# Order of the two heads' transposes and the side jobs in TensorE's stream of a fused decoder layer

## The chip, the cores and the metric

One core of one Trainium2 chip runs the whole program. The metric is the device time of one execution in microseconds (us), from runs whose median, lowest and highest value are given below; one execution more was recorded by the profiler, and every row of a trace comes from that one. Five engines work side by side and meet through semaphores: TensorE (PE; its weight loads are listed as PEld), VectorE (DVE), ScalarE (ACT), GpSimd (POOL) and the DMA queue of SyncE (SP).

## The reference

The input is x (8 sequences of 512 tokens, width 256) and a context of the same shape. Three sublayers follow each other, each added to its input and layer-normed:

- linear attention with 16 heads of 16 columns (q and k through elu + 1, then q (kᵀv), then a projection);
- causal cross attention of x on the context with 16 heads of 64 columns: projections of inputs rounded to 8 bits, softmax(q kᵀ / 8), times v, output projection;
- a mixture of 8 experts with 512 hidden columns, two experts a token, with silu gating.

## The kernel before, in words

The attention part works through the 8 sequences in *rounds*; the experts follow it. A round is the cross attention of one sequence, cut into 64 *units*: 8 pairs of heads, 4 tiles of 128 query rows, 2 heads. Unit u belongs to pair of heads u // 8, to the query tile ORDER[u // 2 % 4] with ORDER = (3, 0, 2, 1), and to head u % 2 of its pair (`unit`, L84). The mask is causal, so that query tile t has only t + 1 blocks of 128 keys: the four couples of units in a pair of heads have 4, 1, 3 and 2 blocks each. Below, "pair u" is the couple of units u and u + 1 with u even (both heads, one query tile), and T(u) are the transposes of unit u.

A unit goes through five engines. TensorE makes its scores (`scores`, L590) in one of three banks of PSUM; VectorE takes them to SBUF with mask and row minimum (`row_min`, L984); ScalarE makes the exponentials and their sum (`exps`, L780); VectorE inverts the sum (`row_inv`, L992); GpSimd multiplies (L1369); TensorE transposes the t + 1 blocks (`transposes`, L606 to L612) into bank 4 for head 0 and into bank 5 for head 1; ScalarE copies bank 4 to SBUF (L803) and VectorE copies bank 5 (L1014). After all 8 units of a pair of heads TensorE multiplies with v (`weighted`, L614 to L629).

Each engine runs its own list in order, written out by hand in a `run` of its own (TensorE L631, ScalarE L794, VectorE L1000, GpSimd L1364). TensorE's loop takes pair after pair: scores of units u + 6 and u + 7 (LOOK is 6), T(u), the *side jobs* of slot u, T(u + 1), at the first couple of a pair of heads `weighted`, the side jobs of slot u + 1. T(u) waits until GpSimd has normalised unit u and until the bank it writes has been read, so T(u + 1) waits for VectorE's copy of T(u − 1):

```python
pe.wait_ge(g_n, at(r.i, UNITS, u + 1))
wait_past(pe, (a_t, d_t)[e], r.i, UNITS // 2, u // 2)
```

Side jobs (`product`, L558) are all other matrix products of the attention part, set to slots by three tables (L101 to L107): projections of the next pairs of heads (K, Q into bank 6; V), the output projection of the sequence before (wo, 24 matmuls, L538; x2T, its transposes, L546; gate, L554) and the linear attention of the next sequence (kv L473, q L465, vTk L482, vTkWp L490, y L499, x1T L507). Q's matmuls are L521, K's L514, V's L528. In a round in the middle, 16 of the 32 pairs have side jobs in their even slot: wo in 4, 6 and 8; kv in 12 and 20; Q in 6, 14, 22, 30, 38, 46, 54 and 62; x2T in 18; q in 26; vTk in 28; y in 38; K in 52. The first round has no jobs of a sequence before it and so 13 such pairs; the last has none of a next sequence and so 9. Side jobs in odd slots stand behind T(u + 1) in either kernel.

The other engines take the results in their own loops, one step a unit. VectorE's step u (L1000 to L1030) is: `row_inv` of unit u + 4, the read of slot u − 1's job (L914 for V, L917 for wo, L922 for kv, L924 for vTk, L927 for y), `z_rest` (L998) at one unit in eight, `row_min` of unit u + 6, the copy of T(u) if u is odd, the read of K or Q of slot u − 1 (L904), and work of the layer norms (L889, L893, L958, L973). ScalarE's step u reads slot u − 1's job if it is one of its own (L760 for K and Q, L765, L767, L769, L771), copies T(u) if u is even, and makes the exponentials of unit u + 6.

Of the kernel before, what the change touches and what calls it, by code (L numbers as in the profile page):

```python
# [83 lines left out]
def unit(u):  # L84

    return u // (2 * TT), ORDER[u // 2 % TT], u % 2


def at(i, per, k):

    return i * per + k
# [81 lines left out]
def decoder_kernel(nc, x, xT, cT, Wq, Wk, Wv, Wp, bq, bk, bv, bp, WQ, WK, WV, WO, bQ, bK, bV, bO,  # L173
# [4 lines left out]
    with ExitStack() as ctx:  # L178
# [155 lines left out]
        def wait_past(eng, semaphore, i, per, k):  # L334

            if not (isinstance(i, int) and at(i, per, k) <= 0):
                eng.wait_ge(semaphore, at(i, per, k))
# [117 lines left out]
        def _(pe):  # L455
# [102 lines left out]
            def product(r, job, k):  # L558
                if job in ("K", "Q"):

                    wait_past(pe, d_z, r.i, PAIRS, k - 2 + (PAIRS if k < 2 else 0))
                    wait_past(pe, d_l, r.i, 2 * PAIRS, kq_events(job, k) - 1)
                    (proj_k if job == "K" else proj_q)(r, k).then_inc(p_kq, 1)
                    return
                if r.number(job, k) > 1:
                    wait_read(pe, r.number(job, k) - 2)
                if job == "V":
                    last = proj_v(r, k)
                elif job == "wo":
                    last = out_rows(r, k)  # L570
                elif job == "x2T":
                    last = x2T(r, k)
                elif job == "gate":
                    last = gate(r)
                elif job == "q":
                    last = q_features(r, k)
                elif job == "kv":
                    last = kv_rows(r, k)
                elif job == "vTk":
                    last = vTk(r)  # L580
                elif job == "vTkWp":
                    last = vTkWp(r)
                elif job == "y":
                    last = lin_rows(r, k)
                else:
                    last = x1T(r, k)
                last.then_inc(p7, 1)


            def scores(r, u):  # L590

                p, t, _ = unit(u)
                n = (t + 1) * P
                if u % (2 * TT) == 0:
                    pe.wait_ge(d_l, at(r.i, 2 * PAIRS, 2 * p + 2))
                wait_past(pe, d_min, r.i, UNITS, u - 1)
                banks = [PS[:, score_bank(r, u + e), :] for e in range(2)]
                for n_part, (q_part, k_part) in enumerate(((QH, KH), (QH, KL), (QL, KH))):
                    for e in range(2):
                        half = slice(e * HD, (e + 1) * HD)  # L600
                        last = mm(banks[e][:, 0:n], q_part[half, p % 2, t * P:(t + 1) * P], k_part[half, p % 2, 0:n],  # L601
                           start=n_part == 0, stop=n_part == 2)
                        if n_part == 2:
                            last.then_inc(p_s, 1)

            def transposes(r, u):  # L606
                p, t, e = unit(u)
                pe.wait_ge(g_n, at(r.i, UNITS, u + 1))
                wait_past(pe, (a_t, d_t)[e], r.i, UNITS // 2, u // 2)
                for j in range(t + 1):  # L610
                    last = nc.tensor.transpose(PS[:, 4 + e, j * P:(j + 1) * P], prob[:, u % BUFS, j * P:(j + 1) * P], ident)  # L611
                last.then_inc(p_t, 1)  # L612

            def weighted(r, p):  # L614

                pe.wait_ge(a_t, at(r.i, UNITS // 2, TT * (p + 1)))
                pe.wait_ge(d_t, at(r.i, UNITS // 2, TT * (p + 1)))
                if p >= 1:
                    wait_read(pe, r.number("V", p))
                else:  # L620
                    wait_read(pe, r.base - 2)
                    wait_read(pe, r.base - 1)
                wait_past(pe, d_z, r.i, PAIRS, p)
                pe.wait_ge(d_l, at(r.i, 2 * PAIRS, 2 * p + 6 if r.ahead else min(2 * p + 6, 2 * PAIRS) if r.own else 0))
                for j in range(TT):
                    for e in range(2):
                        last = mm(PS[e * HD:(e + 1) * HD, 6, j * P:SEQ], V_s[:, p % 2, j, e * HD:(e + 1) * HD],  # L627
                                  PT[2 * (p % 2) + e][:, j, j * P:SEQ], start=j == 0, stop=j == TT - 1)
                last.then_inc(p_z, 1)  # L629

            def run(r):  # L631
                for u in range(0, UNITS, 2):
                    p, n = divmod(u, 2 * TT)
                    if u + LOOK < UNITS or r.ahead:
                        scores(r, u + LOOK)
                    transposes(r, u)
                    for job, k in r.slot(u):
                        product(r, job, k)
                    transposes(r, u + 1)
                    if n == 0 and (p >= 1 or r.tail):  # L640
                        weighted(r, p - 1)
                    for job, k in r.slot(u + 1):
                        product(r, job, k)
# [13 lines left out]
            for u in range(0, LOOK, 2):  # L657
                scores(prologue(), UNITS + u)
            run(first_round())
            for i in range(1, NB - 1):  # L660
                run(middle_round(i))
            run(last_round())
            weighted(epilogue(), -1)
            for _, job, k in epilogue().table:
# [829 lines left out]
```

## Time and profile before

| | us |
|---|---|
| median of 3 runs | 1536.2 |
| lowest and highest run | 1531.11, 1537.26 |
| profiled execution | 1533.81 |
| its span, first to last instruction | 1532.0 |

The mean granted TensorE clock of the profiled execution is 0.939 of full speed. The 8 rounds lie between about 79 us and 935 us of the span. One in the middle takes about 115.7 us; the rows below are of the round whose pair 4 begins at 304.6 us, which is followed by the next from 411 us on.

In a row of the timeline stand the start in us from the span's start, the length in us, the engine, the line of the kernel, the operation, output and input, the shape, the number of instructions merged into the row, and in brackets the idle time of the engine before it and what ended it. Matmuls overlap, so a row of TensorE may begin before the row ahead of it has ended; the chain of waits gives the part that each adds.

### The profile page before, as it was taken

What the parts mean: (1) busy time and instruction counts of PE and PEld (TensorE: products, weight loads), DVE (VectorE), ACT (ScalarE), POOL (GpSimd) and SP (SyncE); (2) the same over time, 40 slices, a digit from 0 to 9 for tenths busy, and PEclk for the clock granted to TensorE, in tenths of its full rate; (3) what the DMA queues carried; (4) which work ended last, traced back from release to release, by engine and by line L of the source; (5) the groups of instructions that cost most, each with busy time, mean ns of one, the idle gap of its engine ahead of it and who ended that gap; (6) DMA issues with size and microseconds to landing.
All of it is one profiled execution on the core that took longest, in us unless ns stands there. A gap on an engine that the chain in (4) does not pass through costs nothing.

```text
span 1532.0 us, 28619 instructions
## 1 busy us (share of the span) xinstructions
PE 1307.2 (85%) x8158; PEld 858.1 (56%) x8159; DVE 1062.1 (69%) x3221; ACT 686.3 (45%) x1803; POOL 614.0 (40%) x1020
## 2 busy tenths in 40 slices
PE   4499899899899899899899898727999999999900
PEld 2266576576576576576576565524666666656600
DVE  5778768768768668768768767695666666666657
ACT  1266656656656656656656657311221222122121
POOL 2135425425425425425425424133444444444445
PEclk9599999999999999999999999857999999999955
DMA  4300000000000000000000000660111111111166
GB/s 155 93 1 15 28 15 15 29 15 15 29 15 15 29 15 15 29 15 15 29 15 15 1 15 2 221 260 28 45 48 45 48 45 48 45 45 47 45 227 219
DMA packets 48956, 78.45 MB, mean 51 GB/s; under 512 B 6736, under 2 KB 29776, under 8 KB 48464
## 3 DMA queue, kind: packets, MB, share of 16 engines
q1 hardware_dynamic: 41936, 58.24, 11.3%
q0 software_dynamic: 6912, 18.88, 3.9%
q8 instruction: 54, 0.88, 0.2%
q14 instruction: 54, 0.44, 0.1%
HBM read 59.41 MB, written 17.69 MB: 50 GB/s over the span
## 4 chain that ended last, share of the span: by engine, by line
PE 65%; DVE 16%; ACT 8%; issue 6%; DMA 3%; POOL 1%; SPq 1%; DVEq 0%; POOLq 0%; ACTq 0%
PE PS L694 16%; PE PS L627 10%; PE PS L717 7%; PE PS L611 7%; PE PS L538 5%; PE PS L601 4%; ACT arena L784 4%; DVE arena L989 3%; PE PS L473 2%; PE PS L528 2%; ACT w3L L760 2%; PE PS L708 2%; PE PS L499 2%; PE PS L465 2%; DMA arena<-x_rows 2%
## 5 line engine op out<-in xcount | busy, mean ns | idle before, releaser
L1369 POOL TENSOR_SCALAR arena<-arena 128x512 f32<-128x512 f32 (+3 forms) x512 | 277.2, 546 | 414.6 <-DVE arena L994 411.3
L784 ACT ACTIVATE arena<-arena 128x512 f32<-128x512 f32 (+3 forms) x512 | 285.4, 558 | 158.4 <-DVE arena L989 154.2
L694 PE MATMUL PS<-arena 128*128 x572 | 270.8, 596 | 0.7 <-DVE arena L1236 0.7
L989 DVE CUSTOM_DVE_ANT_0 arena<-PS,cst 128x512 f32<-128x512 f32 (+3 forms) x512 | 243.3, 476 | 9.9 <-PE PS L601 9.8
L611 PE MATMUL PS<-cst,arena 128*128 128x128 f32 x1280 | 224.7, 288 | 19.1 <-ACT arena L803 10.4
L601 PE MATMUL PS<-w3L 64*128 64x512 f32 (+3 forms) x1536 | 190.2, 353 | 12.5 <-DVE arena L989 12.1
L611 PEld LDWEIGHTS PS<-cst,arena 128*128 128x128 f32 x1280 | 142.2, 143 | 101.2 <-issue 47.2
L864 ACT ACTIVATE hTH<-PS 128x512 fp32r<-128x512 f32 x71 | 42.4, 597 | 323.4 <-PE PS L708 323.4
L627 PE MATMUL PS<-arena 128*64 128x512 f32 (+3 forms) x1024 | 154.9, 443 | 8.9 <-DVE w3L L904 8.2
L803 ACT ACTIVATE arena<-PS 128x512 f32<-128x512 f32 (+3 forms) x256 | 110.2, 431 | 112.7 <-PE PS L611 112.7
L601 PEld LDWEIGHTS PS<-w3L 64*128 64x128 f32 x1536 | 116.1, 188 | 77.3 <-DVE arena L989 48.9
L1412 POOL DMA_INDIRECT expert_rows<-arena,s_idx x71 | 70.9, 998 | 180.7 <-DVE arena L1260 179.8
L694 PEld LDWEIGHTS PS<-arena 128*128 128x128 f32 x572 | 98.5, 191 | 70.7 <-issue 70.7
L904 DVE SCALAR_TENSOR_TENSOR w3L<-PS,arena,w3L 128x512 fp32r<-128x512 f32 x128 | 95.7, 748 | 61.1 <-ACT w3L L760 59.1
L1014 DVE COPY arena<-PS 128x512 f32<-128x512 f32 (+3 forms) x256 | 124.4, 486 | 11.6 <-PE PS L611 11.6
L627 PEld LDWEIGHTS PS<-arena 128*64 128x64 f32 x1024 | 73.5, 137 | 87.7 <-issue 76.1
L1241 DVE TENSOR_TENSOR arena<-PS,arena 128x512 f32<-128x512 f32 x71 | 49.1, 691 | 85.5 <-PE PS L694 85.5
L538 PE MATMUL PS<-w3L,w3H 128*128 128x256 f32 x768 | 100.6, 288 | 1.5 <-issue 1.5
L1401 POOL DMA_INDIRECT arena<-x_rows,g_idx x73 | 72.5, 993 | 62.3 <-POOL g_idx L1399 58.8
L538 PEld LDWEIGHTS PS<-w3L,w3H 128*128 128x128 f32 x768 | 94.9, 191 | 3.7 <-issue 1.7
L784 ACT ACTIVATION_READ_ACCUMULATOR arena<-arena 128x1 f32 x512 | 96.7, 189 | 0.0
L914 DVE TENSOR_TENSOR arena<-PS,arena 128x512 f32<-128x512 f32 x64 | 44.3, 692 | 69.4 <-PE PS L528 68.7
(156 smaller groups left out, 2183.7 us busy)
## 6 DMA issues: line engine op xcount, KB each, us to landing
arena<-expert_rows SPq DMA_DIRECT2D x16, 512.0 KB, 4.3
arena<-in_xT SPq DMA_DIRECT2D x8, 512.0 KB, 3.9
arena<-in_cT SPq DMA_DIRECT2D x8, 512.0 KB, 5.0
arena<-in_x SPq DMA_DIRECT2D x8, 512.0 KB, 4.0
x_rows<-arena SPq DMA_DIRECT2D x8, 512.0 KB, 2.9
arena<-in_W3T SPq DMA_DIRECT2D x1, 4096.0 KB, 14.3
arena<-in_W1T SPq DMA_DIRECT2D x4, 1024.0 KB, 18.6
arena<-in_b SPq DMA_DIRECT2D x2, 2048.0 KB, 10.6
```

Source lines behind the costliest of these rows:

```text
L538: last = mm(B7[:, 0:DIM], z_part[:, p, t * P:(t + 1) * P], w_part[:, p, :], start=p == 0 and n == 0, stop=p == PAIRS - 1 and n == 2)
L601: last = mm(banks[e][:, 0:n], q_part[half, p % 2, t * P:(t + 1) * P], k_part[half, p % 2, 0:n], start=n_part == 0, stop=n_part == 2)
L611: last = nc.tensor.transpose(PS[:, 4 + e, j * P:(j + 1) * P], prob[:, u % BUFS, j * P:(j + 1) * P], ident)
L627: last = mm(PS[e * HD:(e + 1) * HD, 6, j * P:SEQ], V_s[:, p % 2, j, e * HD:(e + 1) * HD], PT[2 * (p % 2) + e][:, j, j * P:SEQ], start=j == ...
L694: last = mm(PS[:, bank + h, :], xgT[:, h, k * P:(k + 1) * P], w_e[:, k * FF:(k + 1) * FF], start=k == 0, stop=k == DC - 1)
L717: last = mm(PS[:, 6, 0:DIM], h_part[:, f * P:(f + 1) * P], w_part[:, f * DIM:(f + 1) * DIM], start=f == 0 and n == 0, stop=f == FC - 1 and ...
L784: A(prob[:, b, 0:n], prob[:, b, 0:n], ACT.Exp, bias=smin[:, b:b + 1], scale=-1.0, accum_out=ssum[:, b:b + 1]).then_inc(a_e, 1)
L803: A(PT[2 * (p % 2)][:, 0:t + 1, t * P:(t + 1) * P], PS[:, 4, 0:(t + 1) * P].rearrange("p (a b) -> p a b", b=P), ACT.Copy).then_inc(a_t, 1)
L904: V.scalar_tensor_tensor(low[:, k % 2, :], B6, bias[:, k:k + 1], high[:, k % 2, :].bitcast(F32), ALU.add, ALU.subtract).then_inc(d_l, 1)
L989: V.tensor_tensor_reduce(prob[:, b, 0:n], PS[:, score_bank(r, u), 0:n], cst[:, C_MASK + SEQ - n:C_MASK + SEQ], 1.0, 3.0 * FAR, ALU.add, AL ...
L1014: V.tensor_copy(PT[2 * (p % 2) + 1][:, 0:t + 1, t * P:(t + 1) * P], PS[:, 5, 0:(t + 1) * P].rearrange("p (a b) -> p a b", b=P)).then_inc(d ...
L1369: G.tensor_scalar(prob[:, b, 0:n], prob[:, b, 0:n], sinv[:, b:b + 1], 1.0, ALU.mult, ALU.mult).then_inc(g_n, 1)
```

## The change

TensorE issues T(u + 1) right behind T(u); the side jobs of slot u come behind both, ahead of `weighted` and of slot u + 1's jobs. No other engine's list is touched, and no instruction is added or taken away.

```diff
                     transposes(r, u)
+                    transposes(r, u + 1)
                     for job, k in r.slot(u):
                         product(r, job, k)
-                    transposes(r, u + 1)
                     if n == 0 and (p >= 1 or r.tail):
                         weighted(r, p - 1)
                     for job, k in r.slot(u + 1):
                         product(r, job, k)
```

## Rows read from the trace of the kernel before

**Rows 1.** The page, part 4: shares of the span in the chain of waits, by engine.

```profile
PE 65%; DVE 16%; ACT 8%; issue 6%; DMA 3%; POOL 1%; SPq 1%; DVEq 0%; POOLq 0%; ACTq 0%
```

**Rows 2.** Groups of TensorE, transposes: busy us, mean ns | idle us before, what ended it.

```profile
L611 PE MATMUL PS<-cst,arena 128*128 128x128 f32 x1280 | 224.7, 288 | 19.1 <-ACT arena L803 10.4 <-DVE arena L1014 4.7 <-POOL arena L1369 0.5
```

**Rows 3.** Chain of waits, pairs 4 to 8 of one round: start, length (us), engine, line, count.

```profile
308.47 0.33 PE PS L611 x3
...
309.51 0.37 PE PS L611 x2
...
309.88 0.43 PE PS L521 x2
...
313.19 0.22 PE PS L611 x2
...
313.95 0.59 PE PS L611 x4
...
317.42 0.44 PE PS L611 x4
```

**Rows 4.** Timeline of VectorE beside it: start, length, line, operation, shape, [idle before].

```profile
309.12 0.55 DVE L1014 COPY arena<-PS 128x384 f32<-128x384 f32 x1
...
313.29 0.42 DVE L917 TENSOR_TENSOR arena<-PS,arena 128x256 f32<-128x256 f32 x1 [2.36 <-PE PS L538]
...
314.11 0.42 DVE L1014 COPY arena<-PS 128x256 f32<-128x256 f32 x1
```

**Rows 5.** Timeline, pairs 44 and 46: transposes that wait for a copy.

```profile
381.85 0.29 DVE L1014 COPY arena<-PS 128x128 f32<-128x128 f32 x1
...
382.28 0.53 PE L611 MATMUL PS<-cst,arena 128*128 128x128 f32 x3 [0.20 <-DVE arena L1014]
...
383.88 0.41 PE L611 MATMUL PS<-cst,arena 128*128 128x128 f32 x2 [0.35 <-ACT arena L803]
```

**Rows 6.** Timeline, pair 12 and what follows it.

```profile
323.18 0.55 PE L611 MATMUL PS<-cst,arena 128*128 128x128 f32 x3
...
323.56 0.28 DVE L1014 COPY arena<-PS 128x128 f32<-128x128 f32 x1
...
323.57 1.89 PE L473 MATMUL PS<-arena 128*128 128x256 f32 x8
...
325.84 0.67 DVE L922 TENSOR_TENSOR arena<-PS,arena 128x512 f32<-128x512 f32 x1
...
330.03 0.63 PE L546 MATMUL PS<-cst,arena 128*128 128x128 f32 x4 [0.77 <-DVE arena L973]
```

**Rows 7.** Timeline, pairs 26 to 30.

```profile
354.52 0.69 ACT L771 ACTIVATE arena<-PS,arena 128x512 f32<-128x512 f32 x1 [0.18 <-PE PS L465]
...
358.97 0.55 DVE L1014 COPY arena<-PS 128x384 f32<-128x384 f32 x1
...
359.67 0.41 PE L611 MATMUL PS<-cst,arena 128*128 128x128 f32 x2
```

**Rows 8.** Timeline, pair 38.

```profile
369.96 0.41 PE L611 MATMUL PS<-cst,arena 128*128 128x128 f32 x2 [0.39 <-ACT arena L803]
...
370.40 0.55 DVE L1014 COPY arena<-PS 128x384 f32<-128x384 f32 x1
...
370.80 1.89 PE L499 MATMUL PS<-arena 128*128 128x256 f32 x8
...
372.52 0.38 PE L611 MATMUL PS<-cst,arena 128*128 128x128 f32 x2
```

**Rows 9.** Timeline, end of the round: pairs 48 and 52, and pair 0 of the next.

```profile
386.95 2.05 PE L611 MATMUL PS<-cst,arena 128*128 128x128 f32 x8
...
396.08 0.59 PE L514 MATMUL PS<-arena 128*128 128x512 bf16 x2 [0.66 <-POOL arena L1347]
...
412.57 2.37 PE L627 MATMUL PS<-arena 128*64 128x512 f32 x16 [0.54 <-DVE w3L L904]
```

**Rows 10.** Windows of 5 us: busy time per engine, granted TensorE clock, DMA share, GB/s.

```profile
385.00:390.00 5.00, 4.12 (x20) 2.51 (x22) 4.90 (x20) 3.73 (x11) 1.57 (x4) 0.67 0.00 2
```

## Prediction

> **What bounds the kernel.** I read first the chain of waits: TensorE holds 65% of the span [rows 1], so what counts is when TensorE stands still, and in the rounds it does so seldom. Then the groups of TensorE: ahead of its transposes it idles 19.1 us in all, 15.1 of them for a copy of an earlier block of transposes (ScalarE's L803 10.4, VectorE's L1014 4.7) and 0.5 for GpSimd's normalisation [rows 2]. So it is the two PSUM banks of the transposes that bind, not the probabilities. Then a round, pair by pair, TensorE's chain beside VectorE's timeline: in pairs 4 to 8 nothing stands still, because a side job (wo2 from 310.31 to 313.19, 2.9 us) lies between T(u) and T(u + 1), and VectorE's copy of T(u − 1) runs under it [rows 3, 4]. That cover is what the change takes from T(u + 1).
>
> **What moves.** Only pairs with a job in the even slot change: 16 in each of the six middle rounds, 13 in the first, 9 in the last, by the tables; the other 138 of 256 stay as they are. No DMA is issued by TensorE and none is moved; SP's and GpSimd's queues are moved past nothing. Where nobody waits the swap costs nothing: the same matmuls in another order. T(u + 1) ends earlier by the job and the job ends later by T(u + 1). What it adds is a wait: T(u + 1) now asks for bank 5 as soon as T(u) has ended. Queued behind it on TensorE are the job, the odd slot's job and the next scores; for the job waits VectorE's read, which in VectorE's list stands ahead of its next row minimum and of the copy of T(u + 1). So a unit that is transposed late makes the next copy late too.
>
> **Price of a wait.** VectorE's copy ended at 381.85 + 0.29 = 382.14 and the transposes behind it began at 382.28: 0.14 later. Three of them behind a wait take 0.53, two 0.41 [rows 5]; a fourth adds 0.11, so four take 0.64. Without a wait, behind other transposes, each takes 0.11 (0.44 for T(9), 0.33 for T(5), 0.22 for T(7)) [rows 3].
>
> **Pairs 4, 6, 8 (wo1; Q and wo2; wo3).** Pair 4 has no wait, but wo1 ends 0.33 later, by T(5), so that its read and all behind it come 0.33 later on VectorE: the copy of T(5) ends at 309.12 + 0.55 + 0.33 = 310.00 [rows 3, 4]. T(6) ends at 309.88, and T(7) would end 0.22 later, at 310.10; with the wait it ends at 310.00 + 0.14 + 0.41 = 310.55. **Cost 0.45.** wo2 then ends at 313.41 + 0.45 = 313.86 (before, T(7) ended at 313.41). From the end of wo2 (313.19) VectorE needed 1.34 until the copy of T(7) was out (314.53), so that this copy ends at 315.20. T(8) ends at 314.54 + 0.45 = 314.99, and T(9) would end at 315.43; it ends at 315.20 + 0.14 + 0.64 = 315.98. **Cost 0.55,** together 1.00.
>
> **Pair 12 (kv0).** T(12) ends at 323.73, VectorE's copy of T(11) at 323.84 [rows 6]. T(13) ends at 323.84 + 0.14 + 0.53 = 324.51 and not at 324.06: 0.45. kv0, which ended at 325.46, ends 0.33 + 0.45 later, at 326.24. VectorE came to it only at 325.84, being busy; now it comes at about 326.34, 0.50 later, and hands this on to the normed rows that x2T waits for at 330.03 [rows 6]. That wait hides TensorE's own 0.45 and shows VectorE's. **Cost 0.50.**
>
> **Pair 30 (Q).** T(31) waits today already: it began at 359.67, 0.15 after the copy of T(29) had ended at 359.52, and Q ran during the wait [rows 7]. Now Q (0.43 [rows 3]) stands behind it and nothing fills the wait. Also the copy comes 0.11 later, since in pair 26 the job q ends later by T(27), one transpose, and ScalarE stood waiting for just that job at 354.52 [rows 7]. **Cost 0.54.**
>
> **Pair 38 (Q, y0).** The copy of T(37) ends at 370.95, T(38) at 370.37 [rows 8]. T(39) ends at 370.95 + 0.14 + 0.41 = 371.50. From the end of T(38) to the end of y0 (372.69) it was 2.32, so y0 ends at 373.82, where T(39) ended at 372.90. **Cost 0.92**.
>
> **The others, at nothing.** In pairs 18, 20, 22, 26 and 28 the copy wanted is long done when T(u) ends, by the cover of the odd job ahead; if that is missing in one of them, it costs what pair 12 shows, 0.45. Pair 14 is followed by x2T's wait of 0.77 [rows 6]; 46, 54 and 62 lie where TensorE waits for VectorE afterwards, as 0.54 ahead of the weighted product in pair 0 [rows 9]. There the wait only changes its name; without that slack each costs about 0.45. In pair 52, T(53) slips into the 0.66 in which K waits for GpSimd [rows 9]: 0.33 on TensorE, but Q then waits for ScalarE as before, so I count no gain. GpSimd's share of these waits, 0.5 us in the whole run [rows 2], I take as nothing; its bound is 0.5 a round, 4 us.
>
> **The sum.** A middle round: 1.00 + 0.50 + 0.54 + 0.92 = 2.96; six make 17.8. The first has pairs 30 and 38 of these (1.46; its pair 12 lies in a stretch with waits behind it), the last pairs 4 to 8 (1.0; its pairs 30 and 38 hold Q alone, with waits behind them). Together 20.2 us on the profiled execution's 1533.8: **1554 us.** That execution lies 2.4 below the median and within the three runs. Lower bound: if a transpose behind a wait costs no more than the gap, pairs 4 to 8 cost 0.61, 12 costs 0.30, 30 costs 0.35, 38 costs 0.72, in all 1.98 a round and 13.6 in the program: 1547. Upper bound with GpSimd's 4 us: 1558.
>
> **Rivals.**
> *The delay is taken back (chance 0.15).* x2T's wait of 0.77 and the waits of 0.66 and 0.54 late in the round [rows 6, 9] could swallow 1.97 of a round's 2.96, if what ends them doesn't follow TensorE. About 1.0 a round stays: 1541. Against it: those waits end a chain that began with a product of TensorE in the same round, so they move along.
>
> *TensorE's clock falls (0.13).* In one window of this round the granted clock was 0.67, between the full level of 2.4 GHz and the half of 1.2, after a stretch of short waits; eight transposes took 2.05 there and 0.59 + 0.44 = 1.03 in pair 8 [rows 3, 9, 10]. Pair 38 would now have two waits (0.39 and 0.72) within 2 us [rows 8]. A fall there in each of the seven rounds with y costs 1.0 each: 7 us more, 1561. The Trainium skill ("TensorE: Matmul & The Clock Gate", section "Loop structure matters more than you think") says that matmuls must come back to back to stay warm and that waits between them let the engine go cold, which speaks against a change that adds waits; this trace agrees so far as its fall comes behind waits, and most waits here brought none.
>
> *No new wait binds, and the gain in pair 52 counts (0.06).* The copies must then be out when T(u) ends: VectorE would have to finish the copies in pairs 6, 8, 12 and 38 some 0.3 to 0.7 earlier than it did. With 0.33 gained in seven rounds, 2.3 us: 1531.5. That T(u + 1) ends early, and its copy can run under the job, speaks for it; that the copy stands behind the job's read in VectorE's list speaks against it.
>
> **How the numbers follow.** The forecast has 0.66, about 1547 to 1558. The range, 1541 to 1565, takes in its bounds, the clock's case and the upper edge of the delay taken back. A measurement tells some 0.5% from no change, 7.7 us: slower means over 1543.9. Slower 0.76 (0.63 of the forecast and the clock's 0.13), the same 0.20 (the rest of the forecast, the delay taken back, part of the last case), faster 0.04.
>
> **What would show it.** Right: idle time of TensorE ahead of L611 put down to VectorE's L1014 grows from 4.7 to about 15 us or more, in pairs 6, 8, 12, 38; a middle round takes 3 us longer; the wait ahead of x2T stays near 0.8 and comes later; VectorE's copies L1014 are as long as before. Wrong: the idle time ahead of L611 doesn't grow, or it grows and the waits ahead of x2T, K and the weighted product shrink by the same; or the clock falls in rounds where it held.

## The result, and the profile after

The kernel after takes 1549.22 us (median of 4 runs, 1547.81 to 1549.9), the kernel before 1534.83 on the same footing (4 runs): a ratio of 1.0097, 95% interval 1.0084 to 1.011, so **slower by 14.4 us**. The span of the profiled execution grew from 1532.0 to 1547.4. Direction and range were right, the size was not: 1554 was forecast, 20.2 us more, and the span grew by 15.4.

The chain of waits on the page of after, shares of the span by engine, as in [rows 1]:

```profile
PE 61%; DVE 18%; ACT 9%; issue 7%; DMA 3%; POOL 1%; SPq 1%; DVEq 0%; POOLq 0%; ACTq 0%
```

TensorE gives up 4 points of the chain; VectorE takes 2, and ScalarE and "issue" (time that no row explains) 1 each. Then the groups of TensorE's transposes and of K's products (columns as in [rows 2]).

```profile
L611 PE MATMUL PS<-cst,arena 128*128 128x128 f32 x1280 | 215.7, 289 | 45.1 <-DVE arena L1014 34.0 <-ACT arena L803 10.4 <-POOL arena L1369 0.5
...
L514 PE MATMUL PS<-arena 128*128 128x512 bf16 x65 | 25.2, 390 | 22.7 <-DVE w3H L998 13.8 <-DVE arena L1064 4.3 <-POOL arena L1347 3.0
```

Ahead of the transposes only the wait for VectorE's copy grew, from 4.7 (16 waits) to 34.0 (68 waits, none over 0.75); ScalarE's 10.4 and GpSimd's 0.5 stand where they stood. K's 13.8 us is no new wait: of its 128 matmuls this trace holds 65, and where the first of two is missing, the row starts late and the gap gets a releaser. The count in a row tells that before the idle time does.

34.0 − 4.7 is 29.3 us, and the kernel lost half of that; most of the other half are waits that stood elsewhere before, as shown below at pair 46. Where the time was lost shows when `weighted` (L627) begins in both traces: 8 marks a round, one for each pair of heads. In each of the six middle rounds the lag of after grows by 0.94 to 0.97 over pairs 4 to 8, by 0.19 at x2T behind pair 12, by 0.53 at pair 30, by 0.77 at pair 38, and by nothing anywhere else that the clock did not make: **2.45 a round** (the differences are taken before rounding). The first round lost 1.8, of which 0.64 at pair 22, the last 0.97, before it gains 1.47 by a fall of the clock that it no longer has (below). The rounds end at about 970 us in before, not at 935; from one `weighted` to the same one a round later a middle round takes 114.81 us in before and 117.26 in after where the clock does not fall in it (the 115.7 given ahead is of a round with a fall). At the end of the rounds the lag is 16.7; the experts behind them took 1.2 less in this trace (483.4 against 484.6 from their first matmul to the end, and 481.6 to 485.1 over all traces of this case), which makes the span's 15.4.

The same stretch as [rows 3] is found in after at 312 to 321 us. Chain of waits:

```profile
313.81 0.48 DVE arena L1014
314.30 0.14 issue
314.43 0.41 PE PS L611 x2
...
319.14 0.35 DVE arena L1014
319.49 0.14 issue
319.63 0.63 PE PS L611 x4
```

Timeline of VectorE beside it, as [rows 4]:

```profile
313.18 0.42 DVE L917 TENSOR_TENSOR arena<-PS,arena 128x256 f32<-128x256 f32 x1 [2.72 <-PE PS L538]
...
313.73 0.55 DVE L1014 COPY arena<-PS 128x384 f32<-128x384 f32 x1
...
318.25 0.42 DVE L917 TENSOR_TENSOR arena<-PS,arena 128x256 f32<-128x256 f32 x1 [2.70 <-PE PS L538]
...
319.06 0.42 DVE L1014 COPY arena<-PS 128x256 f32<-128x256 f32 x1
```

Where before the chain ran through TensorE alone, it now goes over VectorE's copy twice: TensorE stops at T(7) until the copy of T(5) is out (313.73 + 0.55 = 314.28, and 0.14 later it starts) and at T(9) until that of T(7) is. The side job used to lie in this gap.

Pair 12 of after (timeline, TensorE, VectorE and GpSimd), beside [rows 6]:

```profile
329.25 0.52 PE L611 MATMUL PS<-cst,arena 128*128 128x128 f32 x3 [0.27 <-DVE arena L1014]
...
331.08 1.81 POOL L1369 TENSOR_SCALAR arena<-arena 128x256 f32<-128x256 f32 x3
...
331.54 0.69 DVE L922 TENSOR_TENSOR arena<-PS,arena 128x512 f32<-128x512 f32 x1 [0.36 <-PE PS L473]
...
332.82 0.73 DVE L973 TENSOR_SCALAR arena<-arena 128x256 f32<-128x256 f32 x2
...
335.48 0.63 PE L546 MATMUL PS<-cst,arena 128*128 128x128 f32 x4 [0.51 <-DVE arena L973]
```

Pairs 30 and 38 of after (timeline, TensorE and VectorE), beside [rows 7, 8]:

```profile
364.51 0.55 DVE L1014 COPY arena<-PS 128x384 f32<-128x384 f32 x1
...
365.21 0.41 PE L611 MATMUL PS<-cst,arena 128*128 128x128 f32 x2 [0.65 <-DVE arena L1014]
...
375.93 0.41 PE L611 MATMUL PS<-cst,arena 128*128 128x128 f32 x2 [0.39 <-ACT arena L803]
376.38 0.55 DVE L1014 COPY arena<-PS 128x384 f32<-128x384 f32 x1
...
377.08 0.41 PE L611 MATMUL PS<-cst,arena 128*128 128x128 f32 x2 [0.74 <-DVE arena L1014]
377.32 0.59 PE L521 MATMUL PS<-arena 128*128 128x512 bf16 x2
377.76 3.62 PE L499 MATMUL PS<-arena 128*128 128x256 f32 x16
```

T(39) waits 0.74 for a copy that begins where T(38) ends, as worked out; y, which before was split by T(39), now runs in one piece of 16 matmuls behind it. And the clock, in windows of 5 us (columns as in [rows 10], the granted clock third from the end):

```profile
375.00:380.00 5.00, 3.87 (x23) 2.96 (x22) 2.34 (x10) 3.21 (x10) 4.57 (x8) 1.00 0.01 2
...
390.00:395.00 5.00, 3.48 (x21) 2.30 (x18) 4.87 (x17) 3.51 (x12) 2.73 (x6) 0.81 0.00 2
395.00:400.00 5.00, 5.00 (x36) 2.62 (x35) 2.55 (x11) 2.23 (x6) 1.34 (x3) 0.84 0.00 0
```

The window with pair 38 stands at full clock. The fall of this round lies where it lay [rows 10], at the end of pair 46, cut in two by the window's edge. Within the rounds, from 85 us on, either kernel has three falls: before at 385, 500 and 905 us, after at 390, 625 and 860. All but the one at 905 lie behind pair 46 of a round. One more stands behind the last `weighted` in both.

### The profile page after: what moved, and what is told of

The parts are those of the page before. It is cut to its first block, busy times and chain, and to the rows that moved or that the text cites. A ratio compares the mean times of both kernels' runs of the same rounds, so it can differ in the third digit from the quotient of the medians.

```text
span 1547.4 us, 28543 instructions
## 1 busy us (share of the span) xinstructions
PE 1295.8 (84%) x8082; PEld 859.7 (56%) x8159; DVE 1060.4 (69%) x3221; ACT 686.3 (44%) x1803; POOL 614.7 (40%) x1020
## 4 chain that ended last, share of the span: by engine, by line
PE 61%; DVE 18%; ACT 9%; issue 7%; DMA 3%; POOL 1%; SPq 1%; DVEq 0%; POOLq 0%; ACTq 0%
PE PS L694 16%; PE PS L627 10%; PE PS L717 7%; PE PS L611 6%; PE PS L538 5%; ACT arena L784 4%; DVE arena L989 4%; PE PS L601 3%; PE PS L473 2%; ACT w3L L760 2%; PE PS L528 2%; PE PS L708 2%; DVE arena L1014 2%; PE PS L499 2%; DMA arena<-x_rows 2%
## 5 line engine op out<-in xcount | busy, mean ns | idle before, releaser
L611 PE MATMUL PS<-cst,arena 128*128 128x128 f32 x1280 | 215.7, 289 | 45.1 <-DVE arena L1014 34.0
L611 PEld LDWEIGHTS PS<-cst,arena 128*128 128x128 f32 x1280 | 136.6, 143 | 117.8 <-issue 61.2
L627 PE MATMUL PS<-arena 128*64 128x512 f32 (+3 forms) x1024 | 155.0, 444 | 6.7 <-DVE w3L L904 6.0
L904 DVE SCALAR_TENSOR_TENSOR w3L<-PS,arena,w3L 128x512 fp32r<-128x512 f32 x128 | 95.8, 748 | 68.0 <-ACT w3L L760 67.0
L627 PEld LDWEIGHTS PS<-arena 128*64 128x64 f32 x1024 | 73.4, 138 | 85.5 <-issue 73.6
## 6 DMA issues: line engine op xcount, KB each, us to landing
arena<-in_W3T SPq DMA_DIRECT2D x1, 4096.0 KB, 15.5
```

Of the source, the lines that this page charges most:

```text
L904: V.scalar_tensor_tensor(low[:, k % 2, :], B6, bias[:, k:k + 1], high[:, k % 2, :].bitcast(F32), ALU.add, ALU.subtract).then_inc(d_l, 1)
```

## The experiments

Each kernel's lag is read as above, at `weighted`, and given for a middle round at pairs 4 to 8, 12, 30 and 38 (after: 0.97, 0.19, 0.53, 0.77). Times are medians of the runs; ratios are against the kernel before on the same chip (1533.68 us, 16 runs, for the first four; 1534.47, 23 runs, for the next four; 1534.38, 7 runs, for the last). Two theories stand against each other. **Mine:** what costs is five waits for VectorE's copy, in pairs 6, 8, 12, 30 and 38, because the copy is not out when T(u) ends. **The rival:** the cost is in the order as such, two blocks of transposes side by side without a job between them, and grows with the number of swapped pairs.

### Only the five pairs, and all but the five

```diff
                     transposes(r, u)
-                    transposes(r, u + 1)
+                    if u in (6, 8, 12, 30, 38):
+                        transposes(r, u + 1)
                     for job, k in r.slot(u):
                         product(r, job, k)
+                    if not (u in (6, 8, 12, 30, 38)):
+                        transposes(r, u + 1)
```

The second kernel has the two conditions the other way round.

> The new order only in pairs 6, 8, 12, 30 and 38; the old order in all others. Theory (T(u + 1) waits for VectorE's copy of T(u - 1), and only these five pairs have that copy late): nearly the whole loss. Pairs 6 and 8 cost about 0.65 together and not 0.97, since pair 4 no longer delays the copy of T(5) by 0.33; 12 about 0.2, 30 about 0.45, 38 about 0.77: 2.05 a middle round, 14 in the program, about 1547. Rival (every moved side job costs its share, 118 moved pairs): 5 of 16 pairs, about a third of 14.4, 1539.5.

> The complement: the new order in pairs 4, 14, 18, 20, 22, 26, 28, 46, 52, 54 and 62, the old order in the five. Theory: no loss but 0.6 once, in pair 22 of the first round: 1533 to 1536. Rival (every moved job costs its share): two thirds of 14.4, about 1544.

Measured: the five alone 1548.16, ratio 1.0092 (1.0068 to 1.0117); the others alone 1534.88, ratio 1.0006 (0.9992 to 1.0021). Lags of the five: 0.64, 0.19, 0.42, 0.77, together 2.02; of the others 0, 0, 0.12, 0, and 0.64 once, at pair 22 of the first round. The 0.12 is the copy that comes late by pair 26, as the prediction had it. So the rival falls: 11 of a middle round's 16 swapped pairs cost 0.12 together. From the lists of waits, first the five alone, then the others alone (a copy's line moves by 3 with the edit):

```profile
PE PS L611 <- DVE arena L1017: 19.2, 44, 0.7
```

```profile
PE PS L611 <- DVE arena L1017: 18.0, 39, 0.7
```

The same wait by its row, 19.2 and 18.0 us, against 14.5 and 1.2 us of time. A row of waits says that TensorE stood there, not that the program waited: of the 18.0 us 11.5 lie at T(47) and T(63), and there TensorE waited anyway a little later in before. Timeline of TensorE at pair 46, first in before, beside [rows 5], then in after:

```profile
384.29 0.59 PE L521 MATMUL PS<-arena 128*128 128x512 bf16 x2
385.03 0.41 PE L611 MATMUL PS<-cst,arena 128*128 128x128 f32 x2
386.30 0.72 PE L601 MATMUL PS<-w3L 64*128 64x256 f32 x6 [0.86 <-DVE arena L989]
```

```profile
390.62 0.41 PE L611 MATMUL PS<-cst,arena 128*128 128x128 f32 x2 [0.36 <-ACT arena L803]
391.76 0.41 PE L611 MATMUL PS<-cst,arena 128*128 128x128 f32 x2 [0.73 <-DVE arena L1014]
...
393.04 0.94 PE L601 MATMUL PS<-w3L 64*128 64x256 f32 x6 [0.43 <-DVE arena L989]
```

T(47) waits 0.73 in after, and the scores behind it 0.43 in place of 0.86; from the start of T(46) to those scores it is 2.42 in both (386.30 − 383.88 and 393.04 − 390.62). In the same way the wait ahead of `weighted` in pair 0 falls from 0.55 to 0.22 in each round behind T(63).

### All but pair 4

```diff
-                    transposes(r, u + 1)
+                    if u != 4:
+                        transposes(r, u + 1)
                     for job, k in r.slot(u):
                         product(r, job, k)
+                    if not (u != 4):
+                        transposes(r, u + 1)
```

> The changed kernel with pair 4 alone in the old order. Pair 4 has no wait of its own in either kernel. Theory (its job wo1 ends 0.33 earlier in the old order, so VectorE's copy of T(5) is out 0.33 earlier and T(7) waits 0.33 less): TensorE's wait ahead of T(7) falls from 0.26 to under 0.15 in the profile, a middle round gets about 0.33 shorter, 2.3 us in seven rounds: about 1547. Rival (a pair costs only by its own wait): as the changed kernel, 1549, and the wait ahead of T(7) stays at 0.26.

Measured: pairs 4 to 8 cost 0.65 in place of 0.97, all else as after; 1547.44, ratio 1.0094 (1.0061 to 1.0127), whose interval cannot tell 2 us. Timeline of TensorE, T(6) with T(7), then T(8), T(9):

```profile
314.32 0.79 PE L611 MATMUL PS<-cst,arena 128*128 128x128 f32 x4
...
318.88 0.66 PE L611 MATMUL PS<-cst,arena 128*128 128x128 f32 x4
319.89 0.63 PE L611 MATMUL PS<-cst,arena 128*128 128x128 f32 x4 [0.34 <-DVE arena L1017]
```

T(7) follows T(6) in one row of 0.79, where the next four take 0.66: what is left of the wait is 0.13, too short to be listed, and under the 0.15 that was expected. Pair 4's swap waits for nothing itself, and costs nothing without the swaps in 6 and 8 (the kernel with all but the five has it). It costs 0.32 with them, by handing wo1 to VectorE three transposes later: a swap without a wait that makes the next one wait.

### VectorE copies the five blocks first

If it is the copy's lateness, the five waits go away when VectorE makes those copies ahead of the side job's read and the row minimum in its step.

```diff
                         row_inv(r, u + LOOK - 2)
+                    if u in (5, 7, 11, 29, 37):
+                        ve.wait_ge(p_t, at(r.i, UNITS, u + 1))
+                        V.tensor_copy(PT[2 * (p % 2) + 1][:, 0:t + 1, t * P:(t + 1) * P],
...
-                    if e == 1:
+                    if e == 1 and u not in (5, 7, 11, 29, 37):
```

> The changed kernel; in VectorE's steps 5, 7, 11, 29 and 37 the copy of that step's transposes comes ahead of the side job's read and of the row minimum, no other step touched. Theory (the wait is for the copy, and the copy is late for its place in VectorE's list): the waits ahead of T(7), T(9), T(13) and T(31) vanish, the one ahead of T(39) falls by 0.2, since K's read and its wait still stand ahead of that copy: about 0.6 a middle round is left, 1536 to 1541. Rival (the order of TensorE's work costs by itself, by weight loads or by the jobs ending later): the loss stays, 1547 to 1550.

Measured: 0, 0, 0.07, 0.56, at pair 22 of the first round 0.64 again; 1539.51, ratio 1.004 (1.0024 to 1.0057). TensorE's list is the one of after here, so nothing but the copy's place in VectorE's list took 1.8 of the 2.45 back. What is left is pair 38 (timeline):

```profile
373.13 0.41 PE L611 MATMUL PS<-cst,arena 128*128 128x128 f32 x2 [0.39 <-ACT arena L803]
373.39 0.54 DVE L1007 COPY arena<-PS 128x384 f32<-128x384 f32 x1
...
374.07 0.41 PE L611 MATMUL PS<-cst,arena 128*128 128x128 f32 x2 [0.53 <-DVE arena L1007]
```

The copy of T(37) begins 0.26 behind T(38), in after 0.45: only 0.2 is won, since VectorE still has the read of the job before (L904, 0.75 us, until 373.40) in front of this step.

### The jobs ahead of both blocks

The other way to keep the transposes next to each other: all side jobs but K and Q ahead of T(u), K and Q behind T(u + 1).

```diff
+                    for job, k in r.slot(u):
+                        if job not in "KQ":
+                            product(r, job, k)
                     transposes(r, u)
                     transposes(r, u + 1)
                     for job, k in r.slot(u):
-                        product(r, job, k)
+                        if job in "KQ":
+                            product(r, job, k)
```

> The two heads' transposes next to each other as in the changed kernel, but the even slot's jobs other than K and Q stand ahead of both and not behind them; K and Q stand behind both. Theory (what costs is that the job no longer covers VectorE's copy): no wait ahead of T(7), T(9), T(13), T(39); pair 30, whose Q stays behind T(31), still costs 0.5; in pair 38 y0 now also covers ScalarE's 0.39 ahead of T(38), a gain of about 0.6. So about 1530 to 1535, no loss against before. Rival (transposes next to each other cost by themselves, or jobs read later do): 1540 to 1550.

Measured: 0.12, 0.01, 1.28, −0.54; 1539.64, ratio 1.0031 (1.0019 to 1.0043), so the expectation of no loss missed. Pairs 4 to 12, where it was to help, lost almost nothing, and pair 38 gained. Pair 30 ate it. Timeline of TensorE, ScalarE and VectorE:

```profile
356.12 1.98 PE L465 MATMUL PS<-arena 128*128 128x512 f32 x4
...
358.25 0.28 ACT L807 ACTIVATE arena<-PS 128x128 f32<-128x128 f32 x1 [2.86 <-PE PS L611]
...
361.69 0.75 DVE L908 SCALAR_TENSOR_TENSOR w3L<-PS,arena,w3L 128x512 fp32r<-128x512 f32 x1 [2.02 <-ACT w3L L764]
...
363.56 0.55 DVE L1018 COPY arena<-PS 128x384 f32<-128x384 f32 x1
...
364.26 0.41 PE L611 MATMUL PS<-cst,arena 128*128 128x128 f32 x2 [1.30 <-DVE arena L1018]
```

The job q (L465, 1.98 us) now stands ahead of T(26), so ScalarE's copy of T(26) (L807) comes late: ScalarE stands idle 2.86 ahead of it (1.10 in before) and then works without a gap until its read of K (L764) is done, for which VectorE waits 2.02 (1.32 in before) ahead of the copy of T(29). Counted from the scores of pair 26 (355.22; in before 351.49), that copy and T(31) come 0.86 later; Q behind T(31), which ran inside the wait in before, adds its 0.43: 1.29 of the 1.28 measured. My expectation looked at VectorE's five copies and not at ScalarE's, which also stand behind the jobs that it moved.

### VectorE copies T(u + 1) a step earlier

With both blocks together, VectorE need not wait for step u + 1 to copy T(u + 1). In eight pairs (those ahead of pairs 6, 14, ..., 62) it copies in step u, and in 7 and 11 first in its step.

```diff
-                    if e == 1:
+                    if e == 1 and u - 1 not in (4, 12, 20, 28, 36, 44, 52, 60) and u not in (7, 11):
                         ve.wait_ge(p_t, at(r.i, UNITS, u + 1))
...
+                    if u in (4, 12, 20, 28, 36, 44, 52, 60):
+                        ve.wait_ge(p_t, at(r.i, UNITS, u + 2))
+                        V.tensor_copy(PT[2 * (p % 2) + 1][:, 0:t + 1, t * P:(t + 1) * P],
```

> The changed kernel; VectorE copies T(8p + 5) in step 8p + 4 ahead of the read of K, in all eight pairs of heads, and T(7) and T(11) ahead of their step's other work. Theory (the copy is late for its place in VectorE's list; during the read of K VectorE waits some 0.9 for ScalarE, and the transposes are there already): the waits for VectorE's copy all but vanish, the new order then costs nothing, pair 30 gains 0.3, and in pairs 46 and 62 the copy leaves the chain on which the next scores and the weighted product wait, 0.5 each: 1.4 a round under before, 1520 to 1528. Rival (those chains are set by the row minima or by ScalarE, not by the copy): 1532 to 1538, the waits ahead of the scores and the weighted product grow by what the transposes no longer wait.

Measured: −0.04, −0.22, −0.31, −0.16, and −0.28 and −0.35 in pairs 46 and 62; 1523.44, ratio 0.9933 (0.9917 to 0.9949). Group of TensorE and timeline of pair 38:

```profile
L611 PE MATMUL PS<-cst,arena 128*128 128x128 f32 x1280 | 205.1, 287 | 16.3 <-ACT arena L803 10.6 <-DVE arena L1018 4.5 <-POOL arena L1377 0.6
```

```profile
367.27 0.56 DVE L1022 COPY arena<-PS 128x384 f32<-128x384 f32 x1 [0.28 <-PE PS L611]
...
368.35 0.63 PE L611 MATMUL PS<-cst,arena 128*128 128x128 f32 x4 [0.39 <-ACT arena L803]
```

The wait for VectorE is back at before's size (4.5 against 4.7), with all pairs swapped: the copy is out 0.5 us ahead of T(38), and T(38) and T(39) run as one row.

### How much of that has nothing to do with the change

The early copy also helps a kernel whose transposes are apart. Three of the eight (36, 44, 60) on the kernel before, and the same three on the kernel after:

```diff
-                    if e == 1:
+                    if e == 1 and u - 1 not in (36, 44, 60):
...
+                    if u in (36, 44, 60):
+                        ve.wait_ge(p_t, at(r.i, UNITS, u + 2))
```

> The kernel before, TensorE untouched; VectorE copies T(37), T(45) and T(61) a step early, ahead of the read of K (pairs 36, 44 and 60, which have no even job). Theory: pair 38 gains nothing (its y0 covers the copy), 46 and 62 gain 0.5 each by the shorter chain: 1 a round, 1524 to 1528, so that this gain is VectorE's order and not the new order of TensorE. Rival as in the run with all copies early: 1532 to 1535.

> The changed kernel with the same three early copies (T(37), T(45), T(61)). Theory: pair 38's cost of 0.77 goes, as T(39) waits no more, and T(38), T(39), Q, y0 follow each other, 0.9 less a round in the seven rounds with y; pairs 46 and 62 gain 0.5 each as in the kernel before: 15 less in all, about 1534. The waits in pairs 6, 8, 12 and 30 stay as in the changed kernel. Rival (the copy isn't what T(39) waits for): 1547 to 1550.

Measured on before: 1526.05, ratio 0.9952 (0.9934 to 0.9969), by −0.28 at pair 46 and −0.35 at pair 62 of a middle round, where 0.5 each was meant. That and the like in the first and last round make 5.1 us. Of the profiled execution's 7.9, another 1.5 is the fall of the clock behind the last `weighted`, which it does not have, and 1.4 the experts; why the median of six runs is 8.4 lower too isn't shown. On after: 0.97, 0.19, 0.53, −0.16 and again −0.28 and −0.35; 1538.64, ratio 1.0027 (1.0015 to 1.0039). Pair 38's 0.77 is gone, by one copy made a step earlier, and the other terms stand, as the theory of single waits wants it. The gain in 46 and 62 was mis-sized: timeline of TensorE, pair 46 of the first of the two kernels.

```profile
383.37 0.59 PE L521 MATMUL PS<-arena 128*128 128x512 bf16 x2
383.80 0.38 PE L611 MATMUL PS<-cst,arena 128*128 128x128 f32 x2
```

T(47) now begins 0.43 after Q, in before 0.74 after it (385.03 − 384.29): Q lay in the wait already, and only the rest of it could be won.

So three early copies gain 8.4 us in the old order of TensorE (5.1 by the marks), where all of them gain 11 in the new one. What the latter has beyond is 0.7 a round by the marks, at pairs 12, 30 and 38; whether the other early copies would give some of it in the old order was not tried.

### y ahead of the transposes in pair 38

To the early copies comes the one job that gained in front: y0.

```diff
+                    for job, k in r.slot(u):
+                        if u == 38 and job == "y":
+                            product(r, job, k)
                     transposes(r, u)
                     transposes(r, u + 1)
                     for job, k in r.slot(u):
-                        product(r, job, k)
+                        if not (u == 38 and job == "y"):
+                            product(r, job, k)
```

> The kernel with all early copies, and in pair 38 the job y0 ahead of T(38) and T(39), Q behind them. Theory (a side job is cover, and belongs ahead of the wait that is longest): the wait of 0.39 ahead of T(38) for ScalarE's copy is filled by y0; 0.4 less in each of the seven rounds with y, 2.8 us under the run with all early copies, about 1520 to 1522 (the clock's falls move single rounds by up to 1 us either way). Rival (VectorE and ScalarE, which get T(38) later, give it back in the next pair): as that run, 1523 to 1525.

Measured: pair 38 gains 0.38 more in every round that has y; **1518.37, ratio 0.9897 (0.9881 to 0.9914),** the fastest version, faster than both kernels and below the 1520 to 1522 that were expected. Timeline of TensorE:

```profile
365.68 1.99 PE L499 MATMUL PS<-arena 128*128 128x256 f32 x8
367.51 0.60 PE L611 MATMUL PS<-cst,arena 128*128 128x128 f32 x4
```

y0 fills the 0.39 in which T(38) waited for ScalarE's copy: no wait is listed ahead of the four transposes any more. Per round 0.38 in seven rounds makes 2.7 of the 5.1 us against the version without it, which was measured on another chip. In the profiled executions, 5.7 apart, one fall of the clock less makes about 1.7 and the experts 1.6; whether the medians differ by the same is not shown.

## Why the prediction was right, and where it was off

**The mechanism** held in its main steps; those that failed are named at pairs 12 and 38 and at the first round. The bank of head 1 binds; the copy is out 0.14 before the transposes that wait for it; a restarted block takes 0.41, 0.52 or 0.63; the five pairs named carry 2.02 of 2.45 (the five alone), pair 4 without a wait of its own gives 0.32 more, forecast 0.33, and pair 26 gives 0.12, forecast 0.11. Moving the copies in VectorE's list alone took most of it back, which no account of TensorE's order explains.

**Pairs 4 to 8:** 1.00 forecast, 0.97 measured. **Pair 30:** 0.54 and 0.53; its wait of 0.65 is no longer covered by Q. **Others at nothing:** 0.12 with pair 26's, which was counted in pair 30; in the middle rounds right.

**Pair 12:** 0.50 forecast, 0.19 measured; this term made most of the miss. The step that failed is "hands this on to the normed rows that x2T waits for". VectorE did come to kv0 0.44 later (331.54 − 325.84, less the lag of 5.26 so far) and left the copy of T(13) 0.47 later. But the two normed rows (L973) behind it took 0.73 us, where in before they took 1.01, as these rows of VectorE and GpSimd in the timeline of before show:

```profile
325.83 1.82 POOL L1369 TENSOR_SCALAR arena<-arena 128x256 f32<-128x256 f32 x3
...
327.10 1.01 DVE L973 TENSOR_SCALAR arena<-arena 128x256 f32<-128x256 f32 x2
```

There GpSimd worked until 327.65, 0.55 us into L973; in after it was done at 331.08 + 1.81 = 332.89, 0.07 us into it. VectorE lost its delay where it no longer met GpSimd: 0.47 − 0.28 = 0.19, the lag measured. Over all 32 such instructions the mean fell from 473 to 425 ns. The eleven traces have 352 of them. The 241 that met no GpSimd instruction took 0.40 to 0.42 us, and so did 35 that met less than 0.2 us of one; the 53 that began with 0.33 to 0.63 us of one GpSimd multiplication still to come, and met no other, ended 0.14 to 0.15 us after it had ended, however much was left of it. The Trainium skill ("SBUF — State Buffer", section "Who interferes with whom") says that VectorE and GpSimd share a pair of ports that one of them holds for a whole instruction, and that tensor_scalar on VectorE can be of the kind that takes it; the rows agree (0.28 us longer where the two overlap). That VectorE's instruction waits for GpSimd's is what these rows show; that the ports are the reason is the skill's, and no run moved GpSimd alone.

**Pair 38:** 0.92 forecast, 0.77 measured. The step that failed was that Q and y0 take 2.32 from the end of T(39), as they did from the end of T(38). In before those 2.32 held a wait of Q's own: Q is written to bank 6 and waits until VectorE has read K there. Timeline of before:

```profile
369.47 0.75 DVE L904 SCALAR_TENSOR_TENSOR w3L<-PS,arena,w3L 128x512 fp32r<-128x512 f32 x1 [0.86 <-ACT w3L L760]
...
370.37 0.59 PE L521 MATMUL PS<-arena 128*128 128x512 bf16 x2
```

The read ended at 370.22, and Q began 0.15 later, just as T(38) ended (370.37). In after that read is out at 376.20, long before T(39), and Q begins at 377.32, 0.17 before T(39) has ended (377.49). The working carried about 0.16 of a wait along that no longer bound.

**The first round** lost 0.64 at pair 22 that stood in no term. I had set pairs 18 to 28 at nothing by "the cover of the odd job ahead", and named 0.45 as the price where it is missing. That job is the gate of the sequence before, in slot 21. The first round has none, and T(23) waits (timeline of TensorE in after):

```profile
114.55 0.44 PE L611 MATMUL PS<-cst,arena 128*128 128x128 f32 x2
115.45 0.41 PE L611 MATMUL PS<-cst,arena 128*128 128x128 f32 x2 [0.46 <-DVE arena L1014]
```

The tables say which rounds lack a cover, and I read them for the number of jobs alone.

**The sum,** against the span's 15.4: 0.51 less in six rounds is −3.1, the first round +0.4, the clock's falls −0.8, the experts −1.2: 20.2 becomes 15.5. Nothing shows that either of the last two belongs to the change: each comes from one execution of either kernel.

**The rivals.** *The delay is taken back:* of what was priced, only at pair 12, by 0.28. Two of the waits named did shrink. The one ahead of `weighted` (0.55 to 0.22 a round) takes back the swap of pair 62, which was priced at nothing for that reason. The one ahead of x2T (0.77 to 0.51) lost the 0.26 by which TensorE came later than VectorE there (0.45 − 0.19); it had been expected to stay near 0.8. K's wait for GpSimd (4.6 to 3.0 in all) has T(53) in it now, as forecast, and cannot be compared closely, since records of K are missing. *The clock falls at pair 38:* refuted, that window is at 1.00, and no fall of after lies at a pair 38. The Trainium skill ("TensorE: Matmul & The Clock Gate", section "Loop structure matters more than you think") names a long DMA wait between every matmul as what lets the engine go cold; the waits ahead of the transposes are of 0.75 us at most here, and the traces have three falls in the rounds of either kernel, with 29 us more of waits in after. *No wait binds:* refuted by the five pairs, which cost 2.02 a round alone.

## What to carry to other kernels

When work moves out from between two users of one buffer, ask first who empties the buffer and in which step of its list: what filled the gap was the time for the copy, and here the same order costs 1% with the copies where they were and gains 0.7% with the copies a step earlier, though 0.5% is to be had from three such copies without it. Price every moved item at every engine it passes, and in every round with another set of jobs; a wait in the list is a cost only if nothing behind it would have waited anyway (18.0 us of waits cost 1.2, which the interval cannot tell from nothing). Compare two traces by marks that both have, step by step: the sum alone would have hidden that one term was too large by 0.31 and another missing.

## What the runs showed of the hardware that was not expected

Two VectorE instructions of one shape took 0.73 us, and 1.01 where GpSimd's multiplication ran 0.55 us into them; in 53 cases of the eleven traces such an instruction ended 0.14 to 0.15 us after GpSimd's had. Waits of up to 0.75 us ahead of the transposes, at some 50 places more than before, brought no more falls of TensorE's clock in the traces: three in the rounds of either kernel, and five of the six behind pair 46; the mean granted clock of after's four runs is 0.939 to 0.941. The same instructions in the experts took 481.6 to 485.1 us over the eleven traces, one of each kernel, which bounds what a single execution can tell.
